# First loads reordered in a two-layer graph attention kernel: x's first chunk ahead of the first left weights, and one warm-up matmul more

## The chip, the cores and the metric

The kernel runs on all 8 cores of one Trainium2 chip, eight of the 64 batch entries on each core, with no traffic between cores. The time is the device time in microseconds of the slowest core.

## What is computed

For each batch entry (S = 128 tokens, H = 384 features, adjacency 128x128) two layers of this, then a residual and a layer norm without weights:

```python
m_left  = einsum('bsh,oh->bso', h, W_left[l]);  m_right = einsum('bsh,oh->bso', h, W_right[l])
u_left  = einsum('bih,bjh->bij', h, m_left) / sqrt(H);  u_right = einsum('bih,bjh->bij', h, m_right) / sqrt(H)
u = u_left * adj_tri + u_left * diag_mask + u_right * swapaxes(adj_tri, 1, 2)
e = exp(u) * adj
attention = e / (sum(e, axis=2, keepdims=True) + 1e-10)
ctx = attention @ (einsum('bsh,oh->bso', h, W_lin[l]) + b_lin[l])
h = relu(layer_norm(ctx, ln_a[l], ln_b[l]))            # after both layers:
out = layernorm(x + h)
```

All arrays are fp32.

## The kernel before

Each core holds its eight entries as two groups of four, so that a group has 512 tokens (`TOK`). Features lie on the partitions, in three chunks of 128 (`HC`). Every fp32 operand of a product is split into a high part (a cast to fp32r) and a low part (the rest), and each product is three matmuls: high by high, high by low, low by high. The low part always needs the high part first, so for each operand there is a cast and then a subtraction.

The orders of work on SP (all input DMAs), TensorE, ScalarE (ACT), VectorE (DVE) and GpSimd are written out by hand, one block for each engine, and the engines meet at counting semaphores. Each queue is strictly in order: an instruction that waits holds all that stands behind it.

The beginning, around which the change lies:

- SP issues the loads. `first_weights(i)` loads piece i of `FIRST_WEIGHTS` into a raw buffer that is later used for other things (`z`, `hlin`), and counts in `w0_landed[i]`. Piece 0 is the first 128 output columns of the left weights of feature chunk 0 (64 KB in packets of 512 B), piece 1 the other 256 columns (128 KB), piece 2 the right weights of chunk 0 (192 KB); pieces 3 to 6 are those of chunks 1 and 2. `first_x(c)` loads chunk c of the first group's x (256 KB in packets of 2 KB).
- ACT takes the pieces in order: `first_weights_high(i)` waits for piece i and casts it into `w_hi` (line 585), counting in `w0_hi_done`.
- DVE casts x: `first_x_high(i)` (line 822), i = 0 and 1 being the two halves of 256 tokens of chunk 0, 2 and 3 the chunks 1 and 2. It also makes the low parts of both: `first_x_low(c)` (line 826, waits for the casts of x) and `first_weights_low(i)` (line 832, waits for ACT's cast of piece i).
- TensorE first runs `WARM_UP` matmuls of 256 columns on constants that DVE wrote (line 504); their result is not used. Then `project_first()` makes the left and right projections of the first group (line 375): for feature chunk 0, six output blocks one after the other (left 0, 1, 2, right 0, 1, 2), each with three matmuls in the order high by high, low weights, low x. The first of all is cut in two halves of 256 columns, one for each half of x's cast. Chunks 1 and 2 follow, then the linear products and scores (lines 362 to 364) and everything else.

The diff touches `WARM_UP`, SP's first loads and DVE's first instructions. ACT's order is not touched.

Of the kernel before, what the change touches and what calls it, by code (L numbers as in the profile page):

```python
# [29 lines left out]
ONES = 2  # L30
TILE_BANKS = 3
C_BANKS = 3
WARM_UP = 15
WARM_VALUES = (1.6666, -0.6667)
DMA = 16

# [90 lines left out]
def build(nc, x_tok, x_feat, adj_pair, w_feat, b_lin, ln_feat, gain_in, offset_in, identity_in,  # L127
          triangles_in, out):
    ctx = ExitStack()
    with ctx:  # L130
# [180 lines left out]
        @block.sync  # L311
        def _(sp):

            def first_weights(i):
                c, k, first, last = FIRST_WEIGHTS[i]
                sp.dma_start(raw_w[0][k][:, c, first:last], w_feat[0, k, :, c, first:last])\
                  .then_inc(w0_landed[i], DMA)

            def first_x(c):
                sp.dma_start(x_in[0][:, c], x_feat[0, :, c]).then_inc(x0_landed[c], DMA)  # L320

            first_weights(0)
            first_x(0)
            first_weights(1)
            first_weights(2)
            first_x(1)
            first_weights(3)
            first_weights(4)
            first_x(2)
            first_weights(5)  # L330
            first_weights(6)
            sp.dma_start(raw_w[0][LIN], w_feat[0, LIN]).then_inc(lin0_landed, DMA)
            sp.dma_start(bias[:], b_lin.partition_broadcast(P)).then_inc(bias_landed, DMA)
            sp.dma_start(triangles[:], triangles_in).then_inc(triangles_landed, DMA)
            sp.dma_start(adj[0][:], adj_pair[0]).then_inc(adj_landed[0], DMA)
            sp.dma_start(x_in[1][:], x_feat[1]).then_inc(x1_landed, DMA)
            sp.dma_start(adj[1][:], adj_pair[1]).then_inc(adj_landed[1], DMA)
            for k in (LEFT, RIGHT):
                sp.dma_start(raw_w[1][k], w_feat[1, k]).then_inc(w1_landed[k], DMA)
            sp.wait_ge(x0_lo_done, HC)  # L340
            sp.dma_start(raw_w[1][LIN], w_feat[1, LIN]).then_inc(w1_landed[LIN], DMA)
            sp.dma_start(identity[:], identity_in).then_inc(norm_consts_landed, DMA)
            sp.dma_start(ln_feature[:], ln_feat).then_inc(norm_consts_landed, DMA)
            sp.dma_start(gain[:], gain_in.partition_broadcast(P)).then_inc(norm_consts_landed, DMA)
            sp.dma_start(offset[:], offset_in.partition_broadcast(P)).then_inc(norm_consts_landed, DMA)
            for g in range(NG):
                sp.wait_ge(w1_lo_done, g + 1)
                sp.dma_start(residual[g][:], x_tok[g]).then_inc(residual_landed[g], DMA)

            for g, b in ((0, 0), (0, 2), (1, 0)):  # L350
                sp.wait_ge(result_done, g * G + b + 2)
                sp.dma_start(out[g, :, b:b + 2], residual[g][:, b:b + 2]).then_inc(stored, DMA)
            sp.wait_ge(result_done, LAYER1 - 1)
            sp.dma_start(out[1, :, 2], residual[1][:, 2]).then_inc(stored, DMA)
            sp.wait_ge(late_result_done, 1)
            sp.dma_start(out[1, :, 3], residual[1][:, 3]).then_inc(stored, DMA)
            sp.wait_ge(stored, DMA * 5)

        @block.tensor
        def _(pe):  # L360
# [141 lines left out]
            pe.wait_ge(warm_values_set, 2)  # L502
            for _ in range(WARM_UP):
                nc.tensor.matmul(u_bank[0][:, 0], m_lo[:, 0, 0, 0:P], m_lo[:, 0, 0, 0:2 * S], start=True, stop=True)
# [312 lines left out]
        def _(dve):  # L817
            def first_x_high(i):

                c, columns = (0, slice(i * TOK // 2, (i + 1) * TOK // 2)) if i < 2 else (i - 1, slice(0, TOK))  # L820
                dve.wait_ge(x0_landed[c], DMA)
                nc.vector.tensor_copy(ht_hi[0][:, c, columns], x_in[0][:, c, columns]).then_inc(x0_hi_done, 1)

            def first_x_low(c):
                dve.wait_ge(x0_hi_done, c + 2)
                nc.vector.tensor_tensor(ht_lo[0][:, c], x_in[0][:, c], ht_hi[0][:, c].bitcast(F32),
                                        ALU.subtract).then_inc(x0_lo_done, 1)

            def first_weights_low(i):
                c, kind, first, last = FIRST_WEIGHTS[i]  # L830
                dve.wait_ge(w0_hi_done, i + 1)
                nc.vector.tensor_tensor(w_lo[:, 0, kind, c, first:last], raw_w[0][kind][:, c, first:last],
                                        w_hi[:, 0, kind, c, first:last].bitcast(F32), ALU.subtract)\
                  .then_inc(w0_lo_done, 1)
# [217 lines left out]
            columns = m_lo[:, 0, 0, 0:2 * S].bitcast(F32).rearrange("p (c two) -> p c two", two=2)  # L1052
            nc.vector.memset(columns[:, :, 0], WARM_VALUES[0]).then_inc(warm_values_set, 1)
            nc.vector.memset(columns[:, :, 1], WARM_VALUES[1]).then_inc(warm_values_set, 1)
            first_weights_low(0)
            first_x_high(0)
            first_x_high(1)
            first_x_low(0)
            first_weights_low(1)
            first_weights_low(2)  # L1060
# [282 lines left out]
```

## Time and profile before

| | |
|---|---|
| median of 3 runs | 123.46 us (123.02, 123.46, 124.18) |
| the profiled execution's own time | 123.43 us |
| span of its slowest core, core 2 | 121.6 us |
| spans of cores 0 to 7 | 119.7, 119.5, 121.6, 119.6, 119.7, 119.4, 120.7, 120.8 us |
| mean granted TensorE clock, cores 0 to 7 | 0.978, 0.977, 0.966, 0.978, 0.975, 0.975, 0.976, 0.977 |
| PE busy on core 2 | 110.0 us (90%) |
| DVE, ACT, POOL busy on core 2 | 87.3, 66.2, 9.9 us |

The span runs from the first to the last instruction of a core; the execution's own time has some 1.8 us around it. Times in the trace are counted from each core's own start. A busy time of PE contains the latency of single matmuls: in an unbroken row, starts lie closer together than the duration of one. A granted clock of 1.00 is 2.4 GHz, 0.50 is 1.2 GHz. In a timeline, a row that ends in "x2" or more stands for several instructions in a row, and the bracket tells how long the engine was idle before it and what ended that.

### The profile page before, as it was taken

What the parts mean: (1) busy time and instruction counts of PE and PEld (TensorE: products, weight loads), DVE (VectorE), ACT (ScalarE), POOL (GpSimd) and SP (SyncE); (2) the same over time, 40 slices, a digit from 0 to 9 for tenths busy, and PEclk for the clock granted to TensorE, in tenths of its full rate; (3) what the DMA queues carried; (4) which work ended last, traced back from release to release, by engine and by line L of the source; (5) the groups of instructions that cost most, each with busy time, mean ns of one, the idle gap of its engine ahead of it and who ended that gap; (6) DMA issues with size and microseconds to landing.
All of it is one profiled execution on the core that took longest, in us unless ns stands there. A gap on an engine that the chain in (4) does not pass through costs nothing.

```text
span 121.6 us, 1699 instructions; the slowest of 8 cores (119.4 to 121.6 us)
## 1 busy us (share of the span) xinstructions
PE 110.0 (90%) x594; PEld 98.6 (81%) x594; DVE 87.3 (72%) x224; ACT 66.2 (54%) x139; POOL 9.9 (8%) x28
## 2 busy tenths in 40 slices
PE   6499999999999999999999999999999999999100
PEld 6467888999889888999888889999887889997000
DVE  1196308967998489498895685466779997699981
ACT  5044129574323716984556416099454457789990
POOL 3000000000000120000020011000200203420310
PEclk9976999999999999999999999999999999999965
DMA  4699799994000002400340000000000000030306
GB/s 41 206 278 301 143 299 349 341 299 99 3 0 0 5 0 71 188 0 3 75 184 5 0 0 0 0 0 0 5 0 0 0 3 0 0 129 0 129 28 230
DMA packets 4327, 10.38 MB, mean 85 GB/s; under 512 B 608, under 2 KB 2272, under 8 KB 4320
## 3 DMA queue, kind: packets, MB, share of 16 engines
q1 hardware_dynamic: 4320, 10.29, 28.0%
q8 instruction: 4, 0.07, 0.2%
q14 instruction: 3, 0.02, 0.1%
HBM read 8.72 MB, written 1.57 MB: 85 GB/s over the span
## 4 chain that ended last, share of the span: by engine, by line
PE 82%; DVE 9%; DMA 4%; issue 2%; ACT 1%; SPq 0%; DVEq 0%
PE tile L362 16%; PE tile L363 16%; PE tile L364 16%; PE tile L375 6%; PE c_bank L375 6%; PE u_bank L364 5%; PE u_bank L363 5%; PE u_bank L362 5%; DMA x_in<-x_feat_dram 4%; PE tile L499 2%; PE c_bank L488 2%; PE c_bank L483 2%; PE c_bank L481 2%; DVE residual L1014 2%; DVE z L1006 2%
## 5 line engine op out<-in xcount | busy, mean ns | idle before, releaser
L614 ACT ACTIVATE m_hi<-tile 128x512 fp32r<-128x512 f32 x21 | 12.4, 595 | 24.0 <-PE tile L364 19.1
L363 PE MATMUL tile<-ht_lo,w_hi 128*128 128x512 f32 x54 | 21.2, 393 | 0.0
L362 PE MATMUL tile<-ht_hi,w_hi 128*128 128x512 f32 x54 | 21.2, 393 | 0.0
L364 PE MATMUL tile<-ht_hi,w_lo 128*128 128x512 f32 x54 | 21.1, 391 | 0.0
L899 DVE TENSOR_TENSOR m_lo<-tile,m_hi 128x512 fp32r<-128x512 f32 x21 | 14.1, 682 | 6.6 <-ACT m_hi L614 6.6
L362 PE MATMUL tile<-w_hi,ht_hi 128*128 128x384 f32 x48 | 16.3, 339 | 0.0
L363 PE MATMUL tile<-w_lo,ht_hi 128*128 128x384 f32 x48 | 16.2, 338 | 0.0
L364 PE MATMUL tile<-w_hi,ht_lo 128*128 128x384 f32 x48 | 16.2, 337 | 0.0
L362 PE MATMUL u_bank<-m_hi,ht_hi 128*128 128x256 f32 x48 | 13.9, 290 | 0.0
L364 PE MATMUL u_bank<-m_hi,ht_lo 128*128 128x256 f32 x48 | 13.6, 283 | 0.0
L363 PE MATMUL u_bank<-m_lo,ht_hi 128*128 128x256 f32 x48 | 13.6, 283 | 0.0
L364 PEld LDWEIGHTS tile<-ht_hi,w_lo 128*128 128x128 f32 x54 | 10.1, 188 | 2.3
L362 PEld LDWEIGHTS tile<-ht_hi,w_hi 128*128 128x128 f32 x54 | 10.2, 188 | 1.9
L363 PEld LDWEIGHTS tile<-ht_lo,w_hi 128*128 128x128 f32 x54 | 10.2, 188 | 1.8
L625 ACT ACTIVATE hlin_hi<-hlin 128x384 fp32r<-128x384 f32 x14 | 7.2, 523 | 7.5 <-DVE hlin L910 7.4
L362 PEld LDWEIGHTS tile<-w_hi,ht_hi 128*128 128x128 f32 x48 | 9.0, 188 | 0.4 <-issue 0.2
L363 PEld LDWEIGHTS tile<-w_lo,ht_hi 128*128 128x128 f32 x48 | 9.0, 188 | 0.2
L363 PEld LDWEIGHTS u_bank<-m_lo,ht_hi 128*128 128x128 f32 x48 | 9.1, 191 | 0.0
L362 PEld LDWEIGHTS u_bank<-m_hi,ht_hi 128*128 128x128 f32 x48 | 9.1, 191 | 0.0
L364 PEld LDWEIGHTS u_bank<-m_hi,ht_lo 128*128 128x128 f32 x48 | 9.1, 190 | 0.0
L364 PEld LDWEIGHTS tile<-w_hi,ht_lo 128*128 128x128 f32 x48 | 9.0, 188 | 0.0
L1255 POOL TENSOR_TENSOR root<-moments,half 128x2 f32<-128x2 f32 x4 | 2.9, 735 | 68.8 <-DVE moments L972 68.8
(105 smaller groups left out, 219.2 us busy)
## 6 DMA issues: line engine op xcount, KB each, us to landing
residual<-x_tok_dram SPq DMA_DIRECT2D x2, 768.0 KB, 4.3
residual<-w_feat_dram SPq DMA_DIRECT2D x2, 576.0 KB, 15.9
out_dram<-residual SPq DMA_DIRECT2D x3, 384.0 KB, 2.3
adj<-adj_pair_dram SPq DMA_DIRECT2D x2, 512.0 KB, 12.9
z<-w_feat_dram SPq DMA_DIRECT2D x5, 192.0 KB, 5.6
x_in<-x_feat_dram SPq DMA_DIRECT2D x3, 256.0 KB, 4.9
x_in<-x_feat_dram SPq DMA_DIRECT2D x1, 768.0 KB, 13.7
hlin<-w_feat_dram SPq DMA_DIRECT2D x1, 576.0 KB, 8.8
```

Source lines behind the costliest of these rows:

```text
L362: nc.tensor.matmul(dst, lhs_hi, rhs_hi, start=first, stop=False)
L363: nc.tensor.matmul(dst, lhs_hi, rhs_lo, start=False, stop=False)
L364: return nc.tensor.matmul(dst, lhs_lo, rhs_hi, start=False, stop=last)
L375: return nc.tensor.matmul(place(("m", 0, side * HC + oc))[:, columns], w[:, 0, side, hc, chunk(oc)], x[:, hc, columns], start=hc == 0 and ...
L481: nc.tensor.matmul(dst, att_hi[:, b], hlin_hi[:, b, :], start=True, stop=False)
L483: nc.tensor.matmul(dst, att_lo[:, b], hlin_hi[:, b, :], start=False, stop=False)
L488: nc.tensor.matmul(dst, att_hi[:, b], hlin_lo[:, b, :], start=False, stop=True)\
L499: last = nc.tensor.transpose(place(key)[:, chunk(b)], z[g][:, b, chunk(hc)], identity[:])
L614: nc.scalar.activation(m_hi[:, t % HC, t // HC, :], place(key)[:], ACT.Copy)\
L625: nc.scalar.activation(hlin_hi[:, b, 0:H], source, ACT.Copy).then_inc(hlin_hi_done, 1)
L899: nc.vector.tensor_tensor(m_lo[:, t % HC, t // HC, :], place(key)[:], m_hi[:, t % HC, t // HC, :].bitcast(F32), ALU.subtract)\
L1255: nc.gpsimd.tensor_tensor(root[:, k0:k1], source, half[:, 0:k1 - k0], ALU.pow)\
```

## The change

SP loads x's chunk 0 first and then the two pieces of the first left weights. On DVE, both half casts of that chunk stand ahead of the low part of piece 0, which before was first. There are sixteen warm-up matmuls, where there were fifteen.

```diff
--- before.py
+++ after.py
@@ -30,7 +30,7 @@
 ONES = 2
 TILE_BANKS = 3
 C_BANKS = 3
-WARM_UP = 15
+WARM_UP = 16
 WARM_VALUES = (1.6666, -0.6667)
 DMA = 16
 
@@ -319,8 +319,8 @@
             def first_x(c):
                 sp.dma_start(x_in[0][:, c], x_feat[0, :, c]).then_inc(x0_landed[c], DMA)
 
+            first_x(0)
             first_weights(0)
-            first_x(0)
             first_weights(1)
             first_weights(2)
             first_x(1)
@@ -1052,9 +1052,9 @@
             columns = m_lo[:, 0, 0, 0:2 * S].bitcast(F32).rearrange("p (c two) -> p c two", two=2)
             nc.vector.memset(columns[:, :, 0], WARM_VALUES[0]).then_inc(warm_values_set, 1)
             nc.vector.memset(columns[:, :, 1], WARM_VALUES[1]).then_inc(warm_values_set, 1)
-            first_weights_low(0)
             first_x_high(0)
             first_x_high(1)
+            first_weights_low(0)
             first_x_low(0)
             first_weights_low(1)
             first_weights_low(2)
```

## Rows read from the trace of the kernel before

**Rows 1.** The page: granted TensorE clock by 40 slices; the chain's share by engine.

```profile
PEclk9976999999999999999999999999999999999965
...
PE 82%; DVE 9%; DMA 4%; issue 2%; ACT 1%; SPq 0%; DVEq 0%
```

**Rows 2.** Line 375 on cores 0, 1, 2: count, ns (min/median/max), first to last start.

```profile
core 0 of [0, 1, 2, 3, 4, 5, 6, 7], span 119.7 us
...
L375 PE MATMUL tile<-ht_hi,w_hi x10: 352/394/551, 4.7 to 15.9; 128*128 128x512 f32 x8, 128*128 128x256 f32 x2
core 1 of [0, 1, 2, 3, 4, 5, 6, 7], span 119.5 us
...
L375 PE MATMUL tile<-ht_hi,w_hi x10: 301/392/397, 5.8 to 15.9; 128*128 128x512 f32 x8, 128*128 128x256 f32 x2
core 2 of [0, 1, 2, 3, 4, 5, 6, 7], span 121.6 us
...
L375 PE MATMUL tile<-ht_hi,w_hi x10: 303/392/628, 6.2 to 17.9; 128*128 128x512 f32 x8, 128*128 128x256 f32 x2
```

**Rows 3.** Timeline of core 2: start us, us, engine line op, idle before.

```profile
0.73 0.37 SPq L316 DMA_DIRECT2D z<-w_feat_dram  x1
...
1.16 0.42 SPq L320 DMA_DIRECT2D x_in<-x_feat_dram  x1
...
1.19 3.34 PE L504 MATMUL u_bank<-m_lo 128*128 128x256 f32 x15 [1.19 <-DVE m_lo L1054]
...
2.65 0.31 ACT L585 ACTIVATE w_hi<-z 128x128 fp32r<-128x128 f32 x1 [0.63 <-DMA z<-w_feat_dram]
2.99 0.29 DVE L832 TENSOR_TENSOR w_lo<-z,w_hi 128x128 fp32r<-128x128 f32 x1 [1.86 <-ACT w_hi L585]
...
5.75 0.49 DVE L822 CAST ht_hi<-x_in 128x256 fp32r<-128x256 f32 x2 [2.46 <-DMA x_in<-x_feat_dram]
...
6.19 0.49 PE L375 MATMUL tile<-ht_hi,w_hi 128*128 128x256 f32 x2 [1.66 <-DVE ht_hi L822]
6.28 0.69 DVE L826 TENSOR_TENSOR ht_lo<-x_in,ht_hi 128x512 fp32r<-128x512 f32 x1
...
6.55 0.83 ACT L585 ACTIVATE w_hi<-z 128x256 fp32r<-128x256 f32 x2 [3.59 <-DMA z<-w_feat_dram]
...
7.00 0.97 DVE L832 TENSOR_TENSOR w_lo<-z,w_hi 128x256 fp32r<-128x256 f32 x2
...
7.02 0.50 PE L375 MATMUL tile<-ht_lo,w_hi 128*128 128x512 f32 x1
...
7.36 0.47 PE L375 MATMUL tile<-ht_hi,w_hi 128*128 128x512 f32 x1
...
7.63 0.63 PE L375 MATMUL tile<-ht_hi,w_lo 128*128 128x512 f32 x1
...
8.05 0.63 PE L375 MATMUL tile<-ht_lo,w_hi 128*128 128x512 f32 x1
...
11.01 0.39 PE L375 MATMUL c_bank<-ht_hi,w_hi 128*128 128x512 f32 x1
...
11.24 0.40 PE L375 MATMUL c_bank<-ht_hi,w_lo 128*128 128x512 f32 x1
```

**Rows 4.** Timeline of core 0.

```profile
4.23 0.50 DVE L822 CAST ht_hi<-x_in 128x256 fp32r<-128x256 f32 x2 [0.80 <-DMA x_in<-x_feat_dram]
...
6.17 0.42 ACT L585 ACTIVATE w_hi<-z 128x256 fp32r<-128x256 f32 x1 [3.07 <-DMA z<-w_feat_dram]
...
6.64 0.49 PE L375 MATMUL tile<-ht_hi,w_hi 128*128 128x512 f32 x1 [0.64 <-ACT w_hi L585]
```

**Rows 5.** Timeline of core 6, engine PE.

```profile
5.63 0.76 PE L375 MATMUL tile<-ht_hi,w_hi 128*128 128x256 f32 x2 [0.87 <-DVE ht_hi L822]
```

**Rows 6.** Timeline of core 4, engine PE.

```profile
5.95 0.49 PE L375 MATMUL tile<-ht_hi,w_hi 128*128 128x256 f32 x2 [1.24 <-DVE ht_hi L822]
```

**Rows 7.** Window of 1 us of core 2: busy times, clock, DMA share, GB/s.

```profile
3.00:4.00 1.00, 1.00 (x7) 1.00 (x6) 0.28 (x1) 0.00 (x0) 0.00 (x0) 1.00 0.33 83
```

## The prediction

> **What bounds the kernel now.** I read the page first. Its chain gives 82% of the span to PE, and the row of granted clock shows PE at its upper level everywhere but in the third and fourth of 40 slices (3.04 us each) and at the very end [rows 1]. So from about 7 us on, TensorE is fed without a break, and an edit that touches only the first 6 us can reach the end in two ways alone: by moving the moment from which PE runs unbroken, or by changing the clock it then runs at. To see how strictly the start carries to the end I read line 375 (the left and right projections of the first group) core by core: start of its last high-high matmul on a ring bank against the span. Core 0: 15.9 and 119.7; core 1: 15.9 and 119.5; core 2: 17.9 and 121.6 [rows 2]. The difference is 103.6 to 103.8 us in each. What is gained or lost by 16 us is gained or lost at the end, one for one, and the metric is the slowest core, here core 2.
>
> The first 11 us of core 2, in order of time [rows 3]: the first piece of the left weights (64 KB, issued 0.73) is cast from 2.65, so it took 1.9 us. x's first chunk (256 KB, issued 1.16) is cast from 5.75, so it took 4.6 us; DMA moved only 83 GB/s between 3 and 4 us [rows 7]. The warm-up matmuls end at 4.53 and PE then stands idle for 1.66 us. Two matmuls of 256 columns start at 6.19, the one with low x at 7.02 (DVE makes low x from 6.28 to 6.97), the next column block at 7.36, and then one follows another. Up to 7.4 us they have the upper clock; from 7.63 a 128x512 matmul takes 0.63 us and starts some 0.43 after the one before, from 11.01 it takes 0.39 and starts after 0.23, as 7.36 to 7.63 nearly shows: the clock stood at 1.2 GHz for about 3.4 us, after a stretch in which PE had stood idle, and is back at 2.4 GHz once PE had been busy.
>
> Two other cores say what matters. On core 0 x's cast starts at 4.23, 1.5 us before core 2's, and its first matmul at 4.7; yet PE stands idle for 0.64 us before 6.64, until the second piece of the left weights (cast from 6.17) is there [rows 4]. It ends within 0.2 us of core 1, whose first matmul started at 5.8 [rows 2]. An earlier x alone is worth nothing; the second weights bound it next. Core 6 begins at 5.63, earlier than core 2, but at 1.2 GHz from its first matmul on (two of 256 columns take 0.76 us, against 0.49 on core 2), and so ends at 120.7, not 119.6 [rows 5]. By the table of times, five cores end at 119.4 to 119.7, cores 6 and 7 at 120.7 and 120.8, core 2 at 121.6.
>
> **The change part by part.** *The order of the DMAs.* The two issues take 0.37 and 0.42 us on SP's queue [rows 3]; swapped, both are still out by 1.6 us, and the second left weights and all later transfers keep place, start and the bytes ahead of them. x is issued 0.43 us sooner. The first weights now have 256 KB ahead: the trace of before shows no such transfer, so I bound their landing. What it does show is when these same 320 KB are all in, at 5.75 on core 2. Late bound: they land when the second left weights did, cast from 6.55, 0.8 later. Early bound: as on core 0, 4.23, 1.5 sooner. I take 5.75, since bytes and queue are the same.
>
> *The first products.* With T the landing of the later of the two (5.75 on core 2) [rows 3], before: two casts of x from T (0.49 together), PE at T + 0.44, low x (0.69) from T + 0.53 to 1.22, its matmul at T + 1.27, the next block at T + 1.61. After: x is already cast, so ACT's cast of the first weights (0.31) sets the first matmul at about T + 0.34, 0.1 sooner. But in DVE's queue the low weights (0.29) now stand between x's casts and low x, and they wait for that cast: T + 0.34 to 0.63, then low x to T + 1.35, its matmul at T + 1.40, the next block at T + 1.74. That is 0.13 later than before. Behind the waiting low weights on DVE stand low x and the second low weights; these take some 0.4 (two pieces take 0.97) and end near T + 1.8, ahead of their matmul at about T + 2.0. On ACT the second piece's cast stands behind the first one's, which ends at T + 0.31; on core 2 it starts at T + 0.80, so nothing moves. The early cast of x costs nothing and buys nothing: DVE was idle for 2.46 us before it. Sum without the clock: +0.13; with the late bound +0.9; with the early bound low x is done by 5.6 and the second piece's cast (6.55 + 0.42) sets 7.0 against 7.36: -0.35.
>
> *The sixteenth warm-up.* A matmul of 256 columns adds 0.21 us at 1.2 GHz and 0.11 at 2.4 (half the 0.43 and 0.23 of 512 columns). It lies in a stretch in which PE has nothing to do until the first matmul, so its own cost is nothing. Cover gone, as on a core whose first matmul comes at 4.7, it costs 0.2, and that core waits for the second weights anyway.
>
> *The clock.* PE's idle stretch on core 2 shrinks from 1.66 by 0.21 and by the 0.1 of the earlier first matmul to about 1.35. Core 4 stood idle 1.24 and kept 2.4 GHz [rows 6]; core 2 with 1.66 lost it. 1.35 lies nearer to the one that kept it. If it is kept, core 2's eight matmuls at 0.43 save 8 x 0.20 = 1.6 us. On core 6 the idle stretch was 0.87 and the clock was not up yet at the first matmul [rows 5]; whether one warm-up more brings it up in time, no row says. Bounds: 0, or 1.1 us on these cores (120.7 against 119.6).
>
> *A rule on the transfers.* The trace has 1.9 us for the 64 KB and 4.6 us for the 256 KB [rows 3]. The Trainium skill ("DMA: Bandwidth & Descriptors", section on the anatomy of one DMA) gives about 2.0 us fixed plus the bytes over 436 GB/s. By it x, issued at 0.73, would land at about 3.3, the first weights at 3.5 and the second near 3.8, and with 1.74 us behind the first weights PE would run unbroken from about 5.2, an estimate from that page that makes 121.3 us of the whole. For the 64 KB the trace agrees with it (1.9), for x of before it does not (4.6 against 2.6), so the sum goes by the rows.
>
> **The rivals.** The profiled execution took 123.43 us with a span of 121.6, so 1.8 lie outside; the median of three is 123.46. Cases are given as slowest core + 1.8.
>
> A, forecast: the slowest core still spends its first unbroken microseconds at 1.2 GHz, as core 2 does now, and the start itself is worth +0.1 to -0.3. 121.6 + 1.8 = 123.4. For it: it needs all eight cores to be spared to gain the whole, and there are two separate ways to lose the clock; the unbroken start is where it was.
>
> B: the shorter idle stretch spares cores like core 2, those like core 6 and 7 stay: 120.8 + 0.1 + 1.8 = 122.7. For it: 1.35 against 1.24 kept. Against it: x itself may land as late as it likes.
>
> C: both are cured, all cores at 119.7: 121.5. For it: both edits (more work ahead, less idle) push that way. Against it: eight cores must all be lucky.
>
> D, slower: the wait for the first weights replaces the wait for x. It acts at ACT's first cast: if the 64 KB behind x land later than x landed before, all products wait, the one with low x too. Price at the late bound: 121.6 + 0.9 + 1.8 = 124.4; and where the clock also stays low from the first matmul to 10.9, (10.9 - 6.9) / 2 = 2.0 in place of 1.6, 124.8. It decides once that delay passes 0.2 us on the slowest core (with the 0.13 of DVE's order a loss that shows), and comes to 1% only with the longer low clock. Against it: the same bytes are in front.
>
> E: the slow stretch of DMA [rows 7] belongs to being second in the queue and x at its head escapes it, the second weights landing sooner too. With both loads in at 4.23 as on core 0, and the second weights 0.8 behind as on core 2, the next block starts at 4.23 + 1.74 = 6.0 in place of 7.36: 123.43 - 1.4 = 122.0. Against it: cores 0 and 2 have the same queue and x's casts 1.5 us apart, so order alone is not what sets it. The formula of the Trainium skill ("DMA: Bandwidth & Descriptors", the anatomy of one DMA) would have it sooner still.
>
> That the change does not do what it says, x's early cast finding the first weights missing, is not apart from A: it is why A gains nothing.
>
> **How the numbers follow.** A 0.42, B 0.22, C 0.18, D 0.13, E 0.05. Within 1% (122.2 to 124.7, about what a measurement of this kernel can tell from no change) lie A, B, most of D and a little of E: 0.70. Faster by more: C and most of E, 0.22. Slower by more: the upper end of D, 0.08. The predicted time is A's, 123.4. The range goes down to C's 121.5 and up to D's 124.5.
>
> **What would show it.** Right: x's casts on DVE at least 0.4 us ahead of ACT's first cast; DVE idle after them until it; low x some 0.7 us after that cast begins; the first matmul about 0.1 sooner after T, the next block 0.1 later; core 0's kind still waiting for the second weights; the last start of line 375's high-high matmul at 15.8 to 16.2 on cores with 2.4 GHz and 16.9 or more on those that lost it, of which at least one is left; span = that start + 103.7. Wrong: no core with 0.63 us matmuls before 11 us (C); the first weights landing after 6 us on most cores (D); the second weights landing before 5 us (E); or a span that does not follow line 375's last start.

## The result, and the profile after

The changed kernel takes 122.86 us in the median (121.85 to 123.78, 15 runs) against 123.38 us (122.81 to 124.18, 15 runs) for the kernel before: ratio 0.9934, 95% interval 0.9909 to 0.9959 (the quotient of the two medians, 0.9958, is just inside it). Executions in the chip's slower state, one of these fifteen and at most two of any kernel below, are left out of every ratio, span and share. On another chip, beside the experiments below, it was 0.9917 (0.9892 to 0.9942). So it is faster by 0.7 and 0.8%, clear of noise, but within the 1% that the prediction took as the bound to no change.

The profiled execution took 122.6 us; its cores span 119.1 to 120.1 us, core 1 being the slowest (before: 119.4 to 121.6). The page of core 1, for [rows 1]:

```profile
PEclk9999999999999999999999999999999999999955
...
PE 81%; DVE 8%; DMA 5%; issue 2%; ACT 1%; SPq 1%; DVEq 0%
```

The clock no longer falls in the third and fourth slice of the slowest core. Line 375 on three cores, for [rows 2]:

```profile
core 0 of [0, 1, 2, 3, 4, 5, 6, 7], span 119.6 us
...
L375 PE MATMUL tile<-ht_hi,w_hi x10: 388/394/748, 4.8 to 16.0; 128*128 128x512 f32 x8, 128*128 128x256 f32 x2
core 1 of [0, 1, 2, 3, 4, 5, 6, 7], span 120.1 us
...
L375 PE MATMUL tile<-ht_hi,w_hi x10: 279/392/494, 4.7 to 16.6; 128*128 128x512 f32 x8, 128*128 128x256 f32 x2
core 5 of [0, 1, 2, 3, 4, 5, 6, 7], span 119.1 us
...
L375 PE MATMUL tile<-ht_hi,w_hi x10: 388/393/682, 4.8 to 15.4; 128*128 128x512 f32 x8, 128*128 128x256 f32 x2
```

Span less last start is 103.5 to 103.8 us on all eight cores, as before, so the start still carries to the end one for one. But the first matmul stands at 4.6 to 4.8 on all eight cores, where it stood anywhere from 4.5 to 6.2, and the last start lies between 15.4 and 16.6. The first 9 us of core 1, in order of time (start us, us, engine, line, what, idle before), for [rows 3]:

```profile
0.73 0.38 SPq L320 DMA_DIRECT2D x_in<-x_feat_dram  x1
...
1.16 1.37 SPq L316 DMA_DIRECT2D z<-w_feat_dram  x3
...
1.19 3.70 PE L504 MATMUL u_bank<-m_lo 128*128 128x256 f32 x16 [1.19 <-DVE m_lo L1054]
...
3.75 0.49 DVE L822 CAST ht_hi<-x_in 128x256 fp32r<-128x256 f32 x2 [2.62 <-DMA x_in<-x_feat_dram]
...
4.22 0.31 ACT L585 ACTIVATE w_hi<-z 128x128 fp32r<-128x128 f32 x1 [2.21 <-DMA z<-w_feat_dram]
...
4.56 0.29 DVE L832 TENSOR_TENSOR w_lo<-z,w_hi 128x128 fp32r<-128x128 f32 x1 [0.31 <-ACT w_hi L585]
...
4.73 0.40 PE L375 MATMUL tile<-ht_hi,w_hi 128*128 128x256 f32 x2
4.77 0.69 DVE L826 TENSOR_TENSOR ht_lo<-x_in,ht_hi 128x512 fp32r<-128x512 f32 x1
...
5.51 0.49 PE L375 MATMUL tile<-ht_lo,w_hi 128*128 128x512 f32 x1
5.67 0.42 ACT L585 ACTIVATE w_hi<-z 128x256 fp32r<-128x256 f32 x1 [1.14 <-DMA z<-w_feat_dram]
...
6.14 0.49 PE L375 MATMUL tile<-ht_hi,w_hi 128*128 128x512 f32 x1
...
7.63 0.40 PE L375 MATMUL tile<-ht_lo,w_hi 128*128 128x512 f32 x1
7.97 0.52 ACT L585 ACTIVATE w_hi<-z 128x384 fp32r<-128x384 f32 x1 [1.88 <-DMA z<-w_feat_dram]
...
8.54 0.50 PE L375 MATMUL c_bank<-ht_hi,w_hi 128*128 128x512 f32 x1 [0.52 <-ACT w_hi L585]
```

x, first in the queue, is cast at 3.75, the first weights at 4.22 and not at the 5.75 of [rows 3]: both are in before the warm-ups end at 4.89, and the first real matmul (4.73) follows them with no idle stretch. On all eight cores x is cast at 3.4 to 4.0 and the first weights at 3.6 to 4.3. Between 3 and 4 us the DMA moved 233 GB/s on core 2, where it had moved 83 [rows 7]. Core 2 shows the largest change: over the eight cores it is 105 to 233, where it was 49 to 224, and the mean is nearly the same, 150 and 143. The slowest cores of this stretch are better off, not the stretch as a whole (columns: window, its length, busy time of the five engines with counts, clock, DMA share, GB/s):

```profile
3.00:4.00 1.00, 1.00 (x7) 1.00 (x6) 0.01 (x1) 0.00 (x0) 0.00 (x0) 1.00 0.73 233
```

On core 1, much of what the early start gives is then given back, at two later waits: the second weights (cast 5.67, block at 6.14) and the third piece, the right weights of chunk 0 (cast 7.97, block at 8.54 after PE has been idle for 0.52 us). Only from there does PE run unbroken. Core 0 shows the other thing that matters, the clock:

```profile
4.77 0.63 PE L375 MATMUL tile<-ht_hi,w_hi 128*128 128x256 f32 x2
...
5.62 0.63 PE L375 MATMUL tile<-ht_lo,w_hi 128*128 128x512 f32 x1
...
6.05 0.75 PE L375 MATMUL tile<-ht_hi,w_hi 128*128 128x512 f32 x1
...
7.18 0.39 PE L375 MATMUL tile<-ht_hi,w_hi 128*128 128x512 f32 x1
```

It begins at 1.2 GHz (0.63 us for two matmuls of 256 columns, called 256s here, and for each 512), like core 6 in [rows 5]. But it has been at work without a break since 1.19, and from 6.9 us on its 512s take 0.39 or 0.40 where one follows another. The low clock falls in large part where PE would have waited for weights anyway (the second weights are cast from 5.53), and the core ends at 119.6. Before, three cores had 512s of 0.63 us up to between 8.3 and 10.2 us; now no core starts one after 6.1.

That low clock has to be read from the lengths and distances of the matmuls. The column of granted clock shows it only where the clock had been up and fell. In the kernel before, core 2 and core 6 both have 512s of 0.63 us at a distance of 0.43; the column says 0.50 for core 2 (first line) and 1.00 for core 6 (second line), which was low from its first matmul:

```profile
8.00:9.00 1.00, 1.00 (x4) 0.75 (x3) 0.96 (x2) 0.43 (x1) 0.00 (x0) 0.50 0.91 281
...
7.00:8.00 1.00, 1.00 (x4) 0.75 (x3) 0.32 (x1) 0.52 (x1) 0.00 (x0) 1.00 0.92 263
```

### The profile page after: what moved, and what is told of

It is laid out like the page before. It is cut to its first block, busy times and chain, and to the rows that moved or that the text cites. A ratio compares the mean times of both kernels' runs of the same rounds, so it can differ in the third digit from the quotient of the medians.

```text
span 119.8 us, 1701 instructions; the slowest of 8 cores (119.1 to 120.1 us)
## 1 busy us (share of the span) xinstructions
PE 109.4 (91%) x595; PEld 97.8 (82%) x595; DVE 87.4 (73%) x224; ACT 66.2 (55%) x139; POOL 9.9 (8%) x28
## 4 chain that ended last, share of the span: by engine, by line
PE 81%; DVE 8%; DMA 4%; issue 2%; ACT 1%; SPq 1%; DVEq 0%
PE tile L362 17%; PE tile L363 17%; PE tile L364 17%; PE c_bank L375 5%; PE u_bank L363 5%; PE u_bank L364 5%; PE u_bank L362 5%; DMA z<-w_feat_dram 4%; PE tile L375 3%; PE tile L499 2%; PE c_bank L488 2%; PE c_bank L483 2%; PE c_bank L481 2%; DVE residual L1014 2%; DVE z L1006 2%
## 5 line engine op out<-in xcount | busy, mean ns | idle before, releaser
L362 PE MATMUL tile<-w_hi,ht_hi 128*128 128x384 f32 x48 | 16.2, 338 | 0.0
L363 PE MATMUL tile<-w_lo,ht_hi 128*128 128x384 f32 x48 | 16.2, 338 | 0.0
L364 PE MATMUL tile<-w_hi,ht_lo 128*128 128x384 f32 x48 | 16.2, 337 | 0.0
L362 PEld LDWEIGHTS tile<-ht_hi,w_hi 128*128 128x128 f32 x54 | 10.2, 188 | 1.9
L363 PEld LDWEIGHTS tile<-ht_lo,w_hi 128*128 128x128 f32 x54 | 10.2, 188 | 1.8
```

Of the source, the lines that this page charges most:

```text
L362: nc.tensor.matmul(dst, lhs_hi, rhs_hi, start=first, stop=False)
L363: nc.tensor.matmul(dst, lhs_hi, rhs_lo, start=False, stop=False)
L364: return nc.tensor.matmul(dst, lhs_lo, rhs_hi, start=False, stop=last)
```

## The experiments

The theory that I set against the rest was this. *Clock theory:* the gain is that the real matmuls follow the warm-ups at once, so that no core is still at 1.2 GHz once PE runs unbroken. *Start theory:* it is the earlier start itself. *Warm-up theory:* it is the sixteenth warm-up. Each kernel ran several times beside the kernel before on the same chip, in three sets. Beside the ratio of times I give, over the runs that count for it, the median of the slowest core's span and the share of single core spans above 120.5 us. In the profile of the kernel before, a core that kept the clock ended at 119.4 to 119.7 and one that lost it at 120.7 or above, so there the share counts lost clocks. It does not do so everywhere: where weights come late, a core passes 120.5 us at the upper clock too (see e6). A median of few runs is also coarse, hence the column with their number.

| kernel | runs counted | ratio to before (95%) | slowest span, median | core spans above 120.5 |
|---|---|---|---|---|
| before, in the three sets | 26, 24, 16 | 1 | 121.55, 121.70, 121.55 | 53%, 57%, 49% |
| changed kernel, first runs | 14 | 0.9934 (0.9909 to 0.9959) | 120.20 | 3% |
| e1: 16 warm-ups only | 11 | 0.998 (0.9943 to 1.0016) | 121.60 | 44% |
| e2: order of the loads only | 9 | 0.9929 (0.9894 to 0.9964) | 121.10 | 22% |
| e3: DVE's order only | 11 | 0.9995 (0.9959 to 1.003) | 121.80 | 53% |
| e4: before, 22 warm-ups | 6 | 0.9885 (0.984 to 0.993) | 120.40 | 0% |
| e5: changed kernel again | 11 | 0.9917 (0.9892 to 0.9942) | 120.60 | 7% |
| e6: changed, 15 warm-ups | 7 | 0.9927 (0.99 to 0.9954) | 121.10 | 16% |
| e7: changed, 20 warm-ups | 6 | 0.9902 (0.9871 to 0.9934) | 120.45 | 4% |
| e8: changed, right weights in two pieces | 12 | 0.9923 (0.9893 to 0.9953) | 120.05 | 5% |
| e9: x behind both left pieces | 4 | 1.0101 (1.0047 to 1.0156) | 122.95 | 75% |
| e10: changed, 8 warm-ups | 10 | 0.9975 (0.9943 to 1.0008) | 121.75 | 57% |
| e11: e8 with 20 warm-ups | 5 | 0.9872 (0.983 to 0.9915) | 120.10 | 0% |
| e12: e4 again | 6 | 0.9878 (0.983 to 0.9926) | 120.30 | 6% |

e1 to e4 are one set, e5 to e8 another, e9 to e12 the third; the first runs of the changed kernel had a kernel before of their own. In each of the 66 runs of the kernel before in the three sets, at least one core is above 120.5 us; so it is in 2 of the 14 first runs of the changed kernel and in 6 of the 11 of e5.

The time is the slowest span and a part outside it, 1.8 to 2.5 us in the medians of the kernels. That part scatters by 0.2 to 0.5 us (standard deviation) between runs of one kernel, and its median differs between e4 and e12, which are the same kernel (2.1 and 1.8). So a small difference of ratios is no difference of starts unless the spans show it too.

**The parts alone: e1, e2, e3.**

```diff
-WARM_UP = 15
+WARM_UP = 16
```

> The kernel before with sixteen warm-up matmuls and nothing else. Clock theory (the change gains because x and the first weights land before the warm-ups end, so that no core falls to 1.2 GHz): one warm-up more closes 0.2 us of an idle stretch of about 1 us, so ratio to before 0.998 to 1.000, and cores whose 512-column matmuls take 0.63 us after 7 us are still there. Warm-up theory (the sixteenth is the whole of it): 0.993 to 0.995, the ratio of the full change (0.9934), with no such core left.

0.998, not to be told from 1. On core 2 the sixteenth changes nothing that matters: x comes late, PE idles, and the 512s take 0.63 us to 9.3 us:

```profile
1.19 3.78 PE L504 MATMUL u_bank<-m_lo 128*128 128x256 f32 x16 [1.19 <-DVE m_lo L1054]
...
6.13 0.77 PE L375 MATMUL tile<-ht_hi,w_hi 128*128 128x256 f32 x2 [1.16 <-DVE ht_hi L822]
...
6.70 0.63 PE L375 MATMUL tile<-ht_hi,w_lo 128*128 128x512 f32 x1
```

The interval just leaves out the 0.9934 of the full change, and two cores of the profile still have 0.63 us matmuls after 7 us. The warm-up theory falls as the whole cause.

```diff
-            first_weights(0)
             first_x(0)
+            first_weights(0)
             first_weights(1)
```

> Only the order of the two loads is swapped; DVE still makes the low part of the first weights before it casts x, and there are fifteen warm-ups. Clock theory: x and the first weights land at 3.4 to 4.3 us as in the changed kernel, DVE casts x only after the low weights, at about 4.3 to 4.6, the first matmul starts at about 4.9 to 5.1, and the ratio is 0.993 to 0.996. DVE's order is then worth at most 0.3 us at a place where the second weights (cast from 5.4 to 6.0) come later anyway. Rival (the early cast of x is needed): 0.997 to 1.000.

0.9929: by time, the order of the loads alone brings what the full change does. By the spans it brings less: the slowest falls from 121.55 to 121.10 in the median, and the rest of the gain lies in the part outside it (2.35 to 1.90). 22% of the core spans are still long, and in the profile three cores have 0.63 us matmuls until after 8.8 us. The first matmul starts at 4.65 to 5.78, where 4.9 to 5.1 was expected. Core 2 shows why:

```profile
1.19 3.57 PE L504 MATMUL u_bank<-m_lo 128*128 128x256 f32 x15 [1.19 <-DVE m_lo L1054]
...
4.38 0.31 ACT L585 ACTIVATE w_hi<-z 128x128 fp32r<-128x128 f32 x1 [2.37 <-DMA z<-w_feat_dram]
...
4.93 0.49 DVE L822 CAST ht_hi<-x_in 128x256 fp32r<-128x256 f32 x2
...
5.36 0.77 PE L375 MATMUL tile<-ht_hi,w_hi 128*128 128x256 f32 x2 [0.60 <-DVE ht_hi L822]
...
5.92 0.63 PE L375 MATMUL tile<-ht_hi,w_lo 128*128 128x512 f32 x1
```

x's cast stands behind the low weights on DVE, which wait for the first weights' cast (4.38), so it starts at 4.93, right behind the low weights; DVE did not wait for x any more. The first matmul comes at 5.36 after 0.60 us idle, and the clock is not up until 10.5. With x cast early the first matmul would have waited only for the cast of the weights, which ends at 4.69, before the warm-ups do. That is worked out from these rows; e6 below has this order.

```diff
-            first_weights_low(0)
             first_x_high(0)
             first_x_high(1)
+            first_weights_low(0)
```

> Only DVE's order is changed; loads as before, fifteen warm-ups. The low part of the first weights, which was done at 3.3 us while x was awaited, now stands behind x's casts (0.5 us). All theories: low weights end 0.8 us after x's landing in place of before it, low x 0.3 later, the next column block 0.2 to 0.3 us later where it does not wait for the second weights: ratio 1.000 to 1.003. A ratio under 0.998 would speak for the early cast as the cause.

0.9995. With x in second place nothing is gained by casting it first, and the small loss that all theories gave is too small to be seen. Its core 2 bears on the clock theory: x came early there (cast at 3.97) and no idle stretch stands behind the warm-ups, yet it is at 1.2 GHz from its first matmul on, waits 0.48 us for the second weights, and stays low past 9.79. To follow the warm-ups at once is thus not always enough:

```profile
4.56 0.63 PE L375 MATMUL tile<-ht_hi,w_hi 128*128 128x256 f32 x2
...
9.79 0.63 PE L375 MATMUL c_bank<-ht_hi,w_lo 128*128 128x512 f32 x1
```

**The clock without the loads: e4 and e12.**

```diff
-WARM_UP = 15
+WARM_UP = 22
```

> The kernel before with twenty-two warm-ups: PE is kept at work until 5.1 to 5.9 us, when x lands, so no idle stretch is left, while loads and casts stay as they are. Clock theory: the clock is up by the time the real matmuls run unbroken (7 us) and stays up, the slowest core's span falls from 121.6 to about 120, and the ratio is 0.992 to 0.996 with x landing as late as before. Start theory (the gain is that the real matmuls begin earlier): nothing is gained, 1.000 to 1.003, as seven warm-ups more can only delay the first matmul.

0.9885, and 0.9878 when run again, lower than the 0.992 to 0.996 that the clock theory had expected of e4. The loads, casts and x's late landing are those of before, and the first real matmul comes at 5.9 to 6.3 us, later than in the changed kernel by more than a microsecond; still this is at least as fast as the changed kernel. By the slowest span the three gain alike: 1.15 us in e4, 1.25 in e12, 1.10 in e5; what e4 and e12 have beyond that lies outside the span. The idle stretch is not gone on every core, as had been expected: core 5 of e4 still waits 0.96 us for x, and three cores of e12 wait 0.35 to 0.65, all at the upper clock behind it. No core of either profile starts a 0.63 us matmul of 512 columns after 6.9 us. On core 7 of e4 the warm-ups themselves fill the time until x is there, and the clock is up by 7.35:

```profile
1.19 5.07 PE L504 MATMUL u_bank<-m_lo 128*128 128x256 f32 x22 [1.19 <-DVE m_lo L1054]
...
6.05 0.74 PE L375 MATMUL tile<-ht_hi,w_hi 128*128 128x256 f32 x2
...
6.59 0.63 PE L375 MATMUL tile<-ht_hi,w_lo 128*128 128x512 f32 x1
...
7.35 0.40 PE L375 MATMUL tile<-ht_hi,w_hi 128*128 128x512 f32 x1
```

Of the start theory's 1.000 to 1.003 nothing is left.

> The kernel before with twenty-two warm-ups, again, beside the others: x second in the queue as before. Clock theory: 0.987 to 0.993 against before, that is, as good as the changed kernel although x is still cast at 4.0 to 5.9 us. If the first run of it was luck: 0.995 or above.

0.9878 is inside that range, so e4 was not luck.

**The start without the clock: e10.**

```diff
-WARM_UP = 16
+WARM_UP = 8
```

> The changed kernel with eight warm-ups, which end at about 3.1 us; x and the first weights land at 3.4 to 4.4 as in the changed kernel, and real matmuls start up to 0.4 us earlier than there, at 4.3 to 4.6. Start theory: ratio to before 0.988 to 0.993, at least as good as the changed kernel (0.9917). Clock theory: the clock has not come up and comes up only once the real matmuls run close together, at 7 to 11 us; most cores have 512-column matmuls of 0.63 us after 7 us, over half of the core spans lie above 120.5 us, and the gain is gone: 0.998 to 1.008.

0.9975. All of the changed kernel's early landing is there, the real matmuls start at 4.0 to 4.95 us, and no gain is left that can be told from none. On all eight cores there are 512s of 0.63 us after 7 us, the last of them between 7.57 and 11.85. Core 3:

```profile
1.19 2.07 PE L504 MATMUL u_bank<-m_lo 128*128 128x256 f32 x8 [1.19 <-DVE m_lo L1054]
...
4.29 0.79 PE L375 MATMUL tile<-ht_hi,w_hi 128*128 128x256 f32 x2 [1.03 <-DVE ht_hi L822]
...
6.53 0.80 PE L375 MATMUL tile<-ht_hi,w_hi 128*128 128x512 f32 x1 [0.52 <-ACT w_hi L585]
...
8.01 0.63 PE L375 MATMUL tile<-ht_hi,w_hi 128*128 128x512 f32 x1
...
11.85 0.63 PE L375 MATMUL c_bank<-ht_hi,w_hi 128*128 128x512 f32 x1
```

The warm-ups end at 3.26, the first real matmul follows at 4.29, and a 512 still takes 0.63 us at 11.85. This core spans 122.0 us. The clock theory expected 0.998 to 1.008, the start theory 0.988 to 0.993; it lies a hair under the first and clear of the second.

**The changed kernel again, and its warm-ups: e5, e6, e7.** e5 is the changed kernel itself; e6 and e7 differ by one number.

```diff
-WARM_UP = 16
+WARM_UP = 15    # e6
+WARM_UP = 20    # e7
```

> The changed kernel once more, as the yardstick for the three kernels that share its chip. Expected 0.991 to 0.996 against before. Median of the slowest core's span over the runs about 120.2 us, and less than one core span in ten above 120.5 us (before: about half of them).

The ratio, 0.9917, and the share, 7%, are as expected; the slowest span's median is 120.60, not 120.2.

> The changed kernel with fifteen warm-ups. Clock theory: with x cast early, the real matmuls follow the warm-ups at once, and one matmul of 0.2 us less leaves no idle stretch (the first weights' cast ends by 4.6); but the row of work before 5 us is 0.2 shorter, so a few more cores start low: share of core spans above 120.5 us between 5 and 20%, ratio 0.992 to 0.997. Rival (the warm-up count decides): as e2, about a fifth of core spans above 120.5 us because the sixteenth is missing; then DVE's order is worth nothing.

0.9927 against 0.9917 for e5: by time the sixteenth cannot be seen. The spans differ: 16% of the core spans are long, with it 3% and 7%; the slowest span's median is 121.1, with it 120.2 and 120.6. But the clock is not what the profile shows behind that. No core of e6 has a 512 of 0.63 us after 6.3, and three are above 120.5 us all the same. Core 3 (120.7) waits for the third piece (first line); cores 4 and 6 (120.9 and 120.8) end 104.5 us after their last start of line 375, 0.7 or more later than the others, and core 4 has a wait of 0.5 us for a low part that DVE makes later on (second line):

```profile
8.90 0.50 PE L375 MATMUL c_bank<-ht_hi,w_hi 128*128 128x512 f32 x1 [0.94 <-ACT w_hi L585]
...
PE u_bank L362 <- DVE m_lo L899: 0.5, 1, 0.5
```

So it is not shown that the sixteenth does anything for the clock once x comes first. e6 does not separate the two theories that it was made for either: 16% lies in the one's range and near the other's fifth, and e2, on another chip and with DVE's old order, had the same 121.1. In the profiles the two differ: three cores of e2 stay low until after 8.8 us, none of e6. That is one execution each, and the times (0.9929 and 0.9927) do not show it. What DVE's order is worth beside the other two edits stays open; it is little.

> The changed kernel with twenty warm-ups. They end at 5.0 to 5.8 us and push the first real matmul back by 0.4 to 0.8. If the third piece of weights (cast from 6.8 to 8.0 us) sets the unbroken start, this delay is absorbed and the ratio to before is within 0.002 of e5's, with no core above 120.5. If the real matmuls' start is what the change gained, it is 0.003 to 0.006 slower than e5.

0.9902, within 0.002 of e5; 2 of 48 core spans are above 120.5 us, where none was expected. The first real matmul moved from 4.4 to 5.1 (e5) to 5.4 to 5.6 us, and nothing was lost: the later waits for weights had that time in them.

**The third piece: e8 and e11.**

```diff
-FIRST_WEIGHTS = [..., (0, RIGHT, 0, H), (1, LEFT, 0, H), ...]
+FIRST_WEIGHTS = [..., (0, RIGHT, 0, P), (0, RIGHT, P, H), (1, LEFT, 0, H), ...]
```

SP, ACT and DVE each have one piece more in the same place of their order; the kernel is a line or two longer there, so line 375 is 376 and line 585 is 586.

> The changed kernel with the right weights of chunk 0 loaded and cast in two pieces (128 and 256 columns), as the left ones are. If the third piece is what holds the matmuls at 7.1 to 8.5 us, the first right block starts 0.3 to 0.6 us sooner and the last of line 375 up to 0.3 us sooner: ratio to before 0.001 to 0.003 under e5's. If the DMA's pace and not the cast of the piece sets it, or one more issue of 0.43 us on SP delays the later loads, nothing: within 0.001 of e5 or above.

The wait is gone where it was looked for. On core 0, three pieces are cast in one row from 5.60, and the first right block (on `c_bank`) starts 0.23 us behind the last left one:

```profile
5.60 0.96 ACT L586 ACTIVATE w_hi<-z 128x256 fp32r<-128x256 f32 x3 [1.60 <-DMA z<-w_feat_dram]
...
6.66 0.49 PE L376 MATMUL tile<-ht_hi,w_lo 128*128 128x512 f32 x1
...
7.69 0.40 PE L376 MATMUL tile<-ht_lo,w_hi 128*128 128x512 f32 x1
...
7.92 0.39 PE L376 MATMUL c_bank<-ht_hi,w_hi 128*128 128x512 f32 x1
```

The third matmul of that block starts at 8.37, where it was 8.87 on core 0 of the changed kernel, and the last start of line 375 lies at 15.2 to 15.9 over the cores, where it was 15.4 to 16.6. The median of all core spans falls from e5's 120.0 to 119.6. But the ratio of times is 0.9923, no better than e5's 0.9917 and not the 0.001 to 0.003 under it that was expected. The slowest spans tell why: seven of the twelve runs have 119.8 to 120.1, but five have 121.1 to 121.4, so their median is 120.05 (e5: 120.60) and their mean 120.5 (e5: 120.6). In the profile, core 1 ends at 120.0 after a last start of 15.5, which is 104.5 and not 103.7 later. Over the profiles of all experiments eight of 96 cores are 104.0 to 104.5 us, so a gain at the start can be lost again further on. What makes the five long runs was not looked into and stays open.

> Both extras on the changed kernel: right weights of chunk 0 in two pieces, twenty warm-ups. With the third piece's wait gone, the later start (5.4 to 5.6 us) is no longer fully hidden, so the two do not add: ratio to before 0.988 to 0.991, median of the slowest core's span 119.9 to 120.3 us, no core span above 120.5 us but by DMA. If the clock is already safe in the changed kernel, no better than it: 0.992.

Both together give 0.9872, just under the range expected. None of the core spans counted is long, and the profiled cores span 119.0 to 119.9 us. This and e4 with its repeat (0.9885, 0.9878) are the lowest ratios of the study; their intervals still touch that of the changed kernel, which did not run in the same sets.

**Where x is late: e9.**

```diff
             first_weights(0)
-            first_x(0)
             first_weights(1)
+            first_x(0)
```

> The kernel before with x's first chunk issued behind both pieces of the left weights. It asks what makes x late in the kernel before. If a slow stretch of some 1.5 us comes at a set time after the first packets and holds whatever is then in flight, x, now wholly behind it, is cast at 5.3 to 6.2 us on nearly every core and never as early as 4.2; the left weights are cast before 4.5. If it is x's own transfer that is slow (4.6 us from issue), x is cast at 6.2 or later. Clock theory for the time: the idle stretch after fifteen warm-ups is as long as or longer than before, ratio 1.000 to 1.008.

x is cast at 5.5 to 6.8 us, four cores under 6.2 and four above, and the second left weights at 3.8 to 5.05, so this does not decide between a slow stretch and a slow transfer. It does confirm what lateness costs. Core 0:

```profile
3.60 0.31 ACT L585 ACTIVATE w_hi<-z 128x128 fp32r<-128x128 f32 x1 [1.59 <-DMA z<-w_feat_dram]
...
6.77 0.50 DVE L822 CAST ht_hi<-x_in 128x256 fp32r<-128x256 f32 x2 [2.54 <-DMA x_in<-x_feat_dram]
...
7.21 0.49 PE L375 MATMUL tile<-ht_hi,w_hi 128*128 128x256 f32 x2 [2.58 <-DVE ht_hi L822]
...
8.05 0.79 PE L375 MATMUL tile<-ht_lo,w_hi 128*128 128x512 f32 x1
```

PE idles 2.58 us, the clock falls once it is back at work and stays low to 11 us, and the ratio is 1.0101 (above the 1.000 to 1.008 that was expected), the one kernel that is slower.

## Why the prediction was right, and where its steps were wrong

**The time.** 123.4 was predicted with 121.5 to 124.5 and a chance of 0.70 for a change within 1%; it came to 0.66% faster. That is inside, but it is not case A: the likeliest case had the slowest core still at 1.2 GHz in its unbroken part, and it is not. That the time stayed inside 1% all the same is luck as far as that case goes: all eight cores were spared, which A had held unlikely, and late weights and the part outside the span took some of it back. The median of 122.86 is nearest to B's 122.7, but B's mechanism, cores like 6 and 7 staying low, did not come either.

**The order of the DMAs** is the step that failed: "I take 5.75, since bytes and queue are the same." The same 320 KB were in at 3.6 to 4.3 us and not at 4.0 to 5.75. The experiments repeat it: 4.0 to 6.2 in the other kernels with the 64 KB first (e1, e3, e4, e12), 3.6 to 4.8 in those with x first. The order changes when the sum is in, not only which part comes first. I had the early bound of 4.23 from core 0 and the slow stretch of [rows 7] before me, and took the row of the slowest core as the nearest. Case E, which had x land early when first, got 0.05 (whether for the reason that it gave is not shown, as e9 left that open); the half of E that did not come is the second weights' earlier landing (cast at 5.4 to 6.0, where E had 5.0).

**"An earlier x alone is worth nothing; the second weights bound it next"** was right, and reached further than I took it: behind the second weights stands the third piece. The last start of line 375 was to be 15.8 to 16.2 on cores with the upper clock; it is 15.4 to 16.6, and with e8's split it is 15.2 to 15.9: the third piece makes part of that.

**The first products.** The order on DVE came out as worked out, but x's casts begin only 0.2 to 0.5 us ahead of ACT's on seven cores (0.7 on one), where the sign was 0.4 at least: low x begins 0.55 us after ACT's cast of the first weights (4.22 to 4.77), where 0.66 was expected, and its matmul waits for it until 5.51. The 0.13 us of loss is not to be found, because the second weights come later still. "The early cast of x costs nothing and buys nothing" is doubtful in its second half where x comes first: e2's core 2 pays 0.60 us of idle time for the lack of it, though no time shows the difference.

**The sixteenth warm-up.** "Its own cost is nothing" holds, and for four more too (e7). That no row told whether it brings the clock up in time was true; e1 says no by itself, and beside the other edits it stays open, as e6's long cores were long for other reasons.

**The clock.** The step "1.35 lies nearer to the one that kept it" asked the right question with a wrong number: no idle stretch was left at all. Its price, 1.6 and 1.1 us on the cores that lose the clock, is borne out: on one chip the slowest span's median fell by 1.1 us (121.70 to 120.60), and by 1.15 and 1.25 us with more warm-ups alone. The sign that I gave for C was no core with 0.63 us matmuls before 11 us; three cores have some, but only up to 6.1, where they cost nothing.

**Cases B and C.** What happened is C, all cores spared, at 0.18. C gave 121.5 us, and the profiled execution took 122.6. Of the 1.1 us, 0.4 is the slowest span (120.1, not 119.7: core 1's wait for the third piece). The other 0.7 is the part outside the span, which the cases took as fixed: 1.8 us before, 2.5 after. Over the runs counted its median is 2.45 and 2.49 in the changed kernel, 2.16 to 2.35 before, and 1.8 to 2.5 in the others. It scatters by 0.2 to 0.5 us from run to run, so it is not shown that the change itself moves it. What sets it was not tried and stays open.

**Case D** (the first weights late behind x) did not come: they land 0.2 to 0.7 us after x.

**A rule on the transfers.** x's chunk took 2.7 to 3.3 us from issue to cast when first, 2.9 to 4.6 when second. The Trainium skill ("DMA: Bandwidth & Descriptors", the anatomy of one DMA) fits about 2.0 us plus the bytes over 436 GB/s to transfers issued by GpSimd; SP issues these. The 2.6 us estimated from it for 256 KB lie just under the low end of the first, and the trace roughly agrees with it there. For the second weights (issued by 1.6, estimated at 3.8 for the bytes in front) it does not: they are cast at 5.4 to 6.0.

## What to carry to other kernels

When an engine is fed without a break from some point on, ask of an edit in front of that point not when the first instruction starts but what the last of the opening waits is, and at which clock the unbroken part begins: here up to 1.5 us of earlier data bought nothing by themselves that can be told from none (e10), and seven matmuls on constants, in time that PE had for the most part to spare, bought as much as the whole change (e4, e12). With twenty or twenty-two warm-ups (e4, e7, e11, e12) no profiled core starts a 512 of 0.63 us after 6.9 us; with eight (e10), every core does. While the opening waits leave room, a few too many cost nothing (e7). On eight cores the slowest counts, so a loss that strikes half of the cores strikes every run (66 of 66 here): look at all cores before taking one chain for the kernel's.

## What the runs showed of the hardware

Two cores with like instructions at like times can run at different levels of the clock: on the kernel before, core 6 made its first matmul after 0.87 us of idle time at 1.2 GHz and core 4 after 1.24 us at 2.4 GHz. An idle stretch behind 15 warm-ups was followed by a fall to 1.2 GHz on core 2 before (1.66 us), on core 0 of e3 (2.16 us) and on three cores of e9 (1.79, 2.19 and 2.58 us); two others of e9, with 1.74 and 1.89 us, kept 2.4 GHz. The column of granted clock shows such a fall (0.50 on core 2 from 8 to 10 us), but reads 1.00 on a core that is at 1.2 GHz from its first matmul on (core 6, 512s of 0.63 us from 6.2 to 8.3 us).

The first 3 us of DMA are not even. The same 320 KB in the same queue were in between 4.0 and 6.2 us after the start with a 64 KB piece in front (40 cores, five profiles), and between 3.6 and 4.8 us with the 256 KB chunk in front (64 cores, eight profiles). Why is not shown.
